# Two masked slots of an attention stage turned into VectorE products, with norm and epsilon steps in other slots

## The chip, the cores and the metric

The kernel runs on one core of a Trainium2 chip. The metric is the device time in microseconds of one execution. TensorE (PE) does the matrix products, VectorE (DVE), ScalarE (ACT) and GpSimd (POOL) the elementwise work, and SyncE (SP) issues most DMAs.

## The reference

```python
x = x + gnn(layernorm(x), adj)       # 16 graphs x 512 nodes x 128, 8 heads of 16
x = x + moe(layernorm(x))            # 8 experts, the top 2 of each token, hidden 341, silu gate

# gnn: scores = q k^T / 4 + log(adj + 1e-6); softmax over keys; times v; @ Wo.T + bo
```

Everything is float32. Since exp(s + log(a)) = exp(s) (a + 1e-6) for a = adj, the adjacency can be put in either as an added logarithm before the exponential or as a factor after it. The kernel uses both ways.

## The kernel before

There are four stages: projections (about the first 80 us), attention with the second norm and the router, the experts (from about 700 us) and the combination. The change touches the attention stage alone.

Attention runs in windows, one for each graph b, by `body(b, n, u, scores, maxima, tail, route, rows)`; u is b mod 2 and picks the buffers. Each window works on several graphs at once: the scores, exponentials and value sums of graph b, the row maxima of graph b+1 (on VectorE), the end of graph b-1 (output projection, residual, second norm), the routing of graph b-2, and the scatter of the rows of graph b-3. The first windows and the last ones lack some of these; the 12 from graph 3 to graph 14 have all of them.

A window has 16 slots. A slot is a key tile `kt = s % 8 // 2` for two pairs of heads, 128 keys by 2 x 512 queries. Slots 0 to 7 are for one group of four heads, 8 to 15 for the other. Every engine has its own program, written in the same order of slots, each in order, and they are held together by semaphores only:

- TensorE, slot s: in masked slots four products of a scaled identity with the high and low part of log(adj + eps) into the score banks `ST[0]`, `ST[1]` (L1052); then two score products (L1058), of which each needs its bank read by the exponential of the slot before; two score products for the maxima of graph b+1 (L1072), which need VectorE's reduction of two slots before; in even slots the value sums of slot s-4 (L1018). Small work stands in single slots: turning the maxima (L1027) in 3 and 11, turning the values (L1032) in 5 and 13, the output projection (L1111) in 9, the ranks in 11, turning the normed rows (L1148) in 15.
- ScalarE: two exponentials per slot into `ex[:, s % RING]` (L796), and behind them the small work of the slot: Ln of adj (`log_mask`, L770 and L773) in 4 and 5, deviation of the second norm (`invert`, L735 and L739) in 11 and 12, the norm itself (L756) in 13.
- VectorE: a reduction of 128x1024 in every slot (L960). In slots of `DVE_SLOTS` it multiplies the exponentials by adj + eps (L967). It also splits the logarithm in slot 6 (L842), takes the residual and statistics in 9 and 10 (L872, L879, L884), and the norm's shift in 12 (L889).
- GpSimd: in `POOL_SLOTS` it multiplies the exponentials by an adj to which it has added eps before (L690, and L714 for the addition); eight indirect DMAs scatter rows (L700) in slots 0, 1, 4, 4, 5, 5, 8, 9.

Masked slots are those of neither list, so before they are 0, 1, 4, 8, 9 and 12: key tile 0, and half of key tile 2. The value sums of a slot pair wait for both slots' products. The even and odd half of a slot on VectorE are written (s, 0) and (s, 1).

Of the kernel before, what the change touches and what calls it, by code (L numbers as in the profile page):

```python
# [64 lines left out]
DVE_SLOTS = (5, 13)  # L65
# [52 lines left out]
def place(nc, ctx):  # L118
# [16 lines left out]
    m.mask = sb("log_adj_T", [P, 2, 2, 2, NODES], F32R)  # L135
# [396 lines left out]
def stage_attention(nc, ctx, m, adj_d, qk_d, rows_d, w13_d, w2_d):  # L532
# [20 lines left out]
    whole = sb("log_adj_whole", [P, 2, NODES])  # L553
# [127 lines left out]
    def gpsimd(pool):  # L681
# [22 lines left out]
        def body(b, n, u, scores, maxima, tail, route, rows):  # L704
            v, nv = 1 - u, n + u
            for s in range(SLOTS):
                if scores and s in POOL_SLOTS:
                    product(b, u, s)
                for i, at in enumerate(SCATTER_SLOTS):
                    if rows and s == at:  # L710
                        scatter(b - 3, 1 - u, i)
                if maxima and s == 5:
                    wait_alone(pool, m, adj_loaded[v], 16 * nv + 16)
                    pool.tensor_scalar(adj[:, v, 1::2, :], adj[:, v, 1::2, :], ADJ_EPS, 1.0,  # L714
                                       ALU.add, ALU.mult).then_inc(adj_ready, 1)
# [4 lines left out]
    def scalar(act):  # L720
# [31 lines left out]
        def norm(c, cn, cu):  # L752
            wait_alone(act, m, scattered[cu], 16 * TILES * TOP * cn)
            wait_alone(act, m, shift_ready, c + 1)
            for t in range(TILES):
                last = act.activation(xn[:, cu, t, 0:HID], m.x[:, c * TILES + t, :], ACT.Identity,  # L756
                                      bias=minus_mean[:, t:t + 1], scale=rstd[:, t:t + 1])
            last.then_inc(xn_ready, 1)
# [7 lines left out]
        def log_mask(b, n, u, k):  # L766

            if k == 0:
                wait_alone(act, m, adj_loaded[u], 16 * n + 16)
                act.activation(mask[:, u, 0, :, :], adj[:, u, 0::2, :], ACT.Ln, bias=eps[:, 0:1])  # L770
            if k == 1:
                wait_alone(act, m, mask_ready, b)
                act.activation(whole[:, :, :], adj[:, u, 0::2, :], ACT.Ln, bias=eps[:, 0:1]  # L773
                               ).then_inc(log_whole, 1)
# [8 lines left out]
        def body(b, n, u, scores, maxima, tail, route, rows):  # L783
            for s in range(SLOTS):
# [32 lines left out]
                if s == 13 and tail:  # L817
                    norm(b - 1, n - (1 - u), 1 - u)
# [4 lines left out]
                if s in (11, 12) and tail:  # L823
                    invert(b - 1, s - 11)
# [6 lines left out]
    def vector(dve):  # L831
# [8 lines left out]
        def split_log(b, u):  # L840
            dve.wait_ge(log_whole, b + 1)
            dve.tensor_tensor(mask[:, u, 1, :, :], whole[:, :, :],  # L842
                              mask[:, u, 0, :, :].bitcast(F32), ALU.subtract
# [108 lines left out]
        def body(b, n, u, scores, maxima, tail, route, rows):  # L952
            for s in range(SLOTS):

                for half in (0, 1):
# [7 lines left out]
                    if half == 1 and scores and s in DVE_SLOTS:  # L963
                        if s == DVE_SLOTS[0]:
                            wait_alone(dve, m, adj_loaded[u], 16 * n + 16)
                        wait_alone(dve, m, exp_ready, EXPS * b + 2 * s + 2)
                        dve.scalar_tensor_tensor(  # L967
                            ex[:, s % RING, :, :],
                            adj[:, u, s % HALF // 2, :].unsqueeze(1).to_broadcast([P, 2, NODES]),
                            ADJ_EPS, ex[:, s % RING, :, :], ALU.add, ALU.mult).then_inc(made_dve, 1)  # L970
# [12 lines left out]
                    if tail and (s, half) in STATS_AT:  # L983
                        norm_stats(b - 1, STATS_AT.index((s, half)))
                    if maxima and (s, half) == (10, 1):
# [5 lines left out]
                    if tail and s == 12 and half == 0:  # L991
                        norm_shift(b - 1)
# [4 lines left out]
    def tensor(pe):  # L997
        def body(b, n, u, scores, maxima, tail, route, rows):
            v, nv = 1 - u, n + u

            def values(vb, vu, s):
# [9 lines left out]
                elif s in MASK_SLOTS:  # L1011
                    pe.wait_ge(exp_ready, EXPS * vb + 2 * s + 2)
# [23 lines left out]
            for s in range(SLOTS):  # L1036
                if scores:
# [10 lines left out]
                    for h in (0, 1):  # L1048
                        if masked:
                            wait_pos(pe, exp_ready, EXPS * b + 2 * s + h - 1)  # L1050
                            for part in (0, 1):
                                pe.matmul(ST[h], ident4[:, :], mask[:, u, part, kt // 2, :],  # L1052
# [88 lines left out]
                if s == 15 and tail:  # L1141
# [4 lines left out]
                    pe.wait_ge(xn_ready, b)  # L1146
# [426 lines left out]
```

## Time and profile before

| | |
|---|---|
| median of 3 runs | 1067.48 us (1062.83 to 1068.44) |
| the profiled execution | 1064.56 us, its span 1062.8 us |
| mean granted clock of TensorE | 0.923 |
| busy in the span | PE 892.1, DVE 808.3, POOL 680.7, ACT 561.7 us |

In a row of the timeline the first number is the start in us from the span's start, the second how long the group took; then engine, line, operation, written and read tiles, and how many instructions were merged. In brackets is the idle time of the engine ahead of it, and what ended it. Busy time of an engine includes time in which an instruction had begun and could not proceed.

### The profile page before, as it was taken

To read this page: it belongs to the slowest core of one execution; us is meant where nothing else is said; L and a number is where in the kernel's file an instruction comes from. 1 tells how busy PE (TensorE), PEld (TensorE's weight loads), DVE (VectorE), ACT (ScalarE), POOL (GpSimd) and SP (SyncE) were. 2 spreads that over 40 slices of the span, in tenths; PEclk is the share of its full clock that TensorE was granted. 3 is DMA by queue.
4 is the path that set the end of the run, shared out by engine and by line. 5 is a ranking of instruction groups with operands and counts; after the bars stand their busy time and mean duration, and the time that the engine had idled before them with its cause. 6 is when DMAs were issued, how large, how long until landed. Compare 5 with 4: busy or idle time off the path is not lost. (4 is left out here: it accounts for less than half of the span.)

```text
span 1062.8 us, 21786 instructions
## 1 busy us (share of the span) xinstructions
PE 892.1 (84%) x5634; PEld 556.6 (52%) x5634; DVE 808.3 (76%) x1791; ACT 561.7 (53%) x1181; POOL 680.7 (64%) x479
## 2 busy tenths in 40 slices
PE   5866999999989988999899989618999999999800
PEld 3542334444444443444344434218999999999800
DVE  7968768888778778777887783247888988998746
ACT  6541646777666667675767676403333333333334
POOL 4540656687788788877887888652555555555534
PEclk9995879999999999999999999758999999999955
DMA  5985122134223331323132210036777777777367
GB/s 180 331 278 183 64 77 94 52 101 111 86 61 105 90 100 55 113 88 95 60 114 85 71 61 19 25 118 197 217 215 215 223 216 213 218 221 218 124 223 255
DMA packets 76740, 148.13 MB, mean 139 GB/s; under 512 B 17312, under 2 KB 38560, under 8 KB 74656
## 3 DMA queue, kind: packets, MB, share of 16 engines
q1 hardware_dynamic: 68000, 129.73, 40.9%
q0 software_dynamic: 8704, 17.97, 4.8%
q8 instruction: 16, 0.26, 0.1%
q14 instruction: 20, 0.16, 0.1%
HBM read 106.99 MB, written 40.13 MB: 138 GB/s over the span
## 5 line engine op out<-in xcount | busy, mean ns | idle before, releaser
L690 POOL TENSOR_TENSOR weights<-weights,adj_T 128x1024 f32<-128x1024 f32 x128 | 306.2, 2415 | 124.6 <-ACT weights L796 123.3
L796 ACT ACTIVATE weights<-psum 128x512 f32<-128x512 f32 x512 | 277.7, 595 | 185.4 <-PE psum L1058 183.9
L960 DVE TENSOR_REDUCE minus_max<-psum 128x2 f32<-128x1024 f32 x256 | 307.9, 1218 | 78.4 <-PE psum L1072 76.9
L1239 POOL DMA_INDIRECT outs_by_choice<-block_out,row_of_result x144 | 158.7, 1102 | 141.7 <-issue 61.0
L1058 PE MATMUL psum<-q_stack,k_stack 50*128 50x512 f32 x512 | 163.3, 515 | 21.3 <-ACT weights L796 19.7
L1355 PE MATMUL psum<-block_T_parts,w_parts 128*128 128x256 f32 x1296 | 175.8, 290 | 4.1 <-DVE block_T_parts L1266 2.9
L1355 PEld LDWEIGHTS psum<-block_T_parts,w_parts 128*128 128x128 f32 x1296 | 160.7, 192 | 13.4 <-DVE block_T_parts L1266 8.1
L700 POOL DMA_INDIRECT rows_by_expert<-xn,row_index x128 | 136.8, 1069 | 34.5 <-issue 31.6
L1018 PE MATMUL psum<-weights,v_pad 128*32 128x512 f32 x1024 | 141.8, 627 | 16.1 <-POOL weights L690 16.0
L1058 PEld LDWEIGHTS psum<-q_stack,k_stack 50*128 50x128 f32 x512 | 63.3, 189 | 169.6 <-ACT weights L796 114.1
L1072 PE MATMUL psum<-k_stack,q_stack 48*128 48x512 f32 x512 | 130.8, 442 | 11.7 <-DVE minus_max L960 8.8
L1052 PE MATMUL psum<-log_adj_T,four_ident 128*128 128x512 f32 x384 | 124.2, 448 | 6.4 <-ACT weights L796 5.4
L1383 ACT COPY block_T<-psum 128x256 f32<-128x256 f32 x72 | 26.8, 372 | 181.5 <-PE psum L1344 174.8
L1368 PE MATMUL psum<-weights 128*128 128x128 f32 x864 | 108.4, 275 | 0.6 <-DVE weights L1296 0.6
L1368 PEld LDWEIGHTS psum<-weights 128*128 128x128 f32 x864 | 102.1, 192 | 0.8 <-DVE weights L1296 0.7
L1052 PEld LDWEIGHTS psum<-log_adj_T,four_ident 128*128 128x128 f32 x384 | 67.3, 202 | 55.8 <-ACT weights L796 44.5
L1296 DVE TENSOR_TENSOR weights<-weights,psum 128x768 f32<-128x768 f32 x72 | 68.7, 954 | 3.1 <-ACT weights L1391 2.6
L1072 PEld LDWEIGHTS psum<-k_stack,q_stack 48*128 48x128 f32 x512 | 56.8, 199 | 18.8 <-DVE minus_max L960 12.9
L1391 ACT ACTIVATE weights<-psum 128x768 f32<-128x768 f32 x72 | 58.7, 816 | 2.0 <-PE psum L1355 2.0
L1018 PEld LDWEIGHTS psum<-weights,v_pad 128*32 128x32 f32 x1024 | 20.5, 110 | 65.1 <-issue 38.5
L1470 DVE SCALAR_TENSOR_TENSOR results_of_choices<-results_of_choices,gates 128x128 f32<-128x128 f32 x64 | 28.1, 500 | 24.2 <-ACT results_of_choices L1460 24.1
L1344 PE MATMUL psum<-ident,block_rows 128*128 128x128 f32 x144 | 28.0, 277 | 20.1 <-DMA block_rows<-rows_by_expert 20.1
(143 smaller groups left out, 1062.9 us busy)
## 6 DMA issues: line engine op xcount, KB each, us to landing
qk_parts_dram<-weights SPq DMA_DIRECT2D x16, 1024.0 KB, 5.0
adj_T<-adjT SPq DMA_DIRECT2D x16, 1024.0 KB, 5.1
w_block<-w SPq DMA_DIRECT2D x36, 384.0 KB, 3.2
weights<-w SPq DMA_DIRECT2D x72, 192.0 KB, 2.6
weights<-w SPq DMA_DIRECT2D x36, 384.0 KB, 3.4
q_stack<-qk_parts_dram SPq DMA_DIRECT2D x192, 64.0 KB, 2.2
k_stack<-qk_parts_dram SPq DMA_DIRECT2D x192, 64.0 KB, 2.2
block_rows<-rows_by_expert SPq DMA_DIRECT2D x72, 130.0 KB, 3.0
```

What stands on the lines that cost most here:

```text
L690: pool.tensor_tensor(ex[:, s % RING, :, :], ex[:, s % RING, :, :], adj[:, u, s % HALF // 2, :].unsqueeze(1).to_broadcast([P, 2, NODES]), A ...
L700: pool.indirect_dma_start(rows_d[:, :], bass.IndirectOffsetOnAxis(ap=pos2[:, cu, t, k:k + 1], axis=0), xn[:, cu, t, :], None).then_inc(sca ...
L796: act.activation(ex[:, s % RING, h, :], ST[h], ACT.Exp, scale=DH ** -0.5).then_inc(exp_ready, 1)
L960: dve.tensor_reduce(mx[:, 2 * (1 - u) + g, col:col + HALF + 1:HALF], SM[s % 2], AX.X, ALU.max, negate=True).then_inc(max_done, 1)
L1018: last = pe.matmul(OT[32 * head:32 * head + 32, :], vp[:, vu, t, g * GROUP + head, :], ex[:, (s + j // 2) % RING, j % 2, :], start=(t == 0 ...
L1052: pe.matmul(ST[h], ident4[:, :], mask[:, u, part, kt // 2, :], start=(part == 0), stop=False)
L1058: pe.matmul(ST[h], ks[row:row + ROWS + SHIFTS, buf, pair, kt * P:(kt + 1) * P], qs[row:row + ROWS + SHIFTS, buf, pair, :], start=not maske ...
L1072: last = pe.matmul(SM[s % 2][:, h, :], qs[row:row + ROWS, buf, pair, qt * P:(qt + 1) * P], ks[row:row + ROWS, buf, pair, :], start=True, s ...
L1239: pool.indirect_dma_start(outs_d[:, :], bass.IndirectOffsetOnAxis(ap=dest[:, q, t:t + 1], axis=0), yr[:, q, t, :], None).then_inc(y_out[q] ...
L1296: dve.tensor_tensor(hid[:, q % 2, :, :], act1[:, q % 2, :, :], H[q % 2][:, :, BLOCK:2 * BLOCK], ALU.mult).then_inc(hid_ready, 1)
L1355: last = pe.matmul(H[q % 2][:, t, a * BLOCK:(a + 1) * BLOCK], w13_parts[:, q % 2, w, c:c + P], xT_parts[:, q % 2, x, :], start=(i == 0), s ...
L1368: last = pe.matmul(Y[:, t2 * P:(t2 + 1) * P], hid[:, (q - 1) % 2, t, t2 * P:(t2 + 1) * P], w2[:, (q - 1) % DEEP, t, :], start=(t == 0), st ...
```

## The change

- `DVE_SLOTS` goes from (5, 13) to (4, 5, 12, 13), so slots 4 and 12 are no longer masked. The masks are kept for slots 0, 1, 8 and 9 (key tile 0) alone, and Ln, its second pass and the split cover one tile instead of two.
- VectorE's products stand at (5, 0) for slot 4, (6, 0) for slot 5, (13, 0) for slot 12 and (13, 1) for slot 13. Before they stood at (5, 1) and (13, 1).
- The two steps of the deviation go to slot 10 of ScalarE, the shift to (10, 1) of VectorE; the norm is done as two tiles in slot 12 and two in slot 13.
- GpSimd adds eps for graph b in slot 1 of its own window instead of slot 5 of the window before.

```diff
-DVE_SLOTS = (5, 13)
+DVE_SLOTS = (4, 5, 12, 13)
+PRODUCT_AT = {(5, 0): 4, (6, 0): 5, (13, 0): 12, (13, 1): 13}
...
-    m.mask = sb("log_adj_T", [P, 2, 2, 2, NODES], F32R)
+    m.mask = sb("log_adj_T", [P, 2, 2, NODES], F32R)
...
-                if maxima and s == 5:
-                    wait_alone(pool, m, adj_loaded[v], 16 * nv + 16)
-                    pool.tensor_scalar(adj[:, v, 1::2, :], adj[:, v, 1::2, :], ADJ_EPS, 1.0,
+                if scores and s == 1:
+                    wait_alone(pool, m, adj_loaded[u], 16 * n + 16)
+                    pool.tensor_scalar(adj[:, u, 1::2, :], adj[:, u, 1::2, :], ADJ_EPS, 1.0,
                                        ALU.add, ALU.mult).then_inc(adj_ready, 1)
...
-        def norm(c, cn, cu):
-            wait_alone(act, m, scattered[cu], 16 * TILES * TOP * cn)
-            wait_alone(act, m, shift_ready, c + 1)
-            for t in range(TILES):
+        def norm(c, cn, cu, k):
+            if k == 0:
+                wait_alone(act, m, scattered[cu], 16 * TILES * TOP * cn)
+                wait_alone(act, m, shift_ready, c + 1)
+            for t in (2 * k, 2 * k + 1):
...
-                act.activation(mask[:, u, 0, :, :], adj[:, u, 0::2, :], ACT.Ln, bias=eps[:, 0:1])
+                act.activation(mask[:, u, 0, :], adj[:, u, 0, :], ACT.Ln, bias=eps[:, 0:1])
...
-                if s == 13 and tail:
-                    norm(b - 1, n - (1 - u), 1 - u)
+                if s in (12, 13) and tail:
+                    norm(b - 1, n - (1 - u), 1 - u, s - 12)
...
-                if s in (11, 12) and tail:
-                    invert(b - 1, s - 11)
+                if s == 10 and tail:
+                    invert(b - 1, 0)
+                    invert(b - 1, 1)
...
-                    if half == 1 and scores and s in DVE_SLOTS:
-                        if s == DVE_SLOTS[0]:
+                    if scores and (s, half) in PRODUCT_AT:
+                        at = PRODUCT_AT[s, half]
+                        if at == DVE_SLOTS[0]:
                             wait_alone(dve, m, adj_loaded[u], 16 * n + 16)
-                        wait_alone(dve, m, exp_ready, EXPS * b + 2 * s + 2)
+                        wait_alone(dve, m, exp_ready, EXPS * b + 2 * at + 2)
...
+                    if tail and (s, half) == (10, 1):
+                        norm_shift(b - 1)
                     if maxima and (s, half) == (10, 1):
                         low_part(b + 1, 0)
...
-                    if tail and s == 12 and half == 0:
-                        norm_shift(b - 1)
...
-                            for part in (0, 1):
-                                pe.matmul(ST[h], ident4[:, :], mask[:, u, part, kt // 2, :],
+                            for part in (0, 1):
+                                pe.matmul(ST[h], ident4[:, :], mask[:, u, part, :],
...
-                    pe.wait_ge(xn_ready, b)
+                    pe.wait_ge(xn_ready, 2 * b)
```

## Rows read from the trace of the kernel before

**Rows 1.** Page, first part: busy us, share of the span, instructions.
```profile
PE 892.1 (84%) x5634; PEld 556.6 (52%) x5634; DVE 808.3 (76%) x1791; ACT 561.7 (53%) x1181; POOL 680.7 (64%) x479
```

**Rows 2.** Busy by stage: PE, PEld, DVE, ACT, POOL; last clock, DMA.
```profile
110.00:640.00 530.00, 488.73 (x2796) 219.15 (x2796) 416.66 (x770) 355.72 (x753) 407.05 (x230) 0.96 0.28 83
```

**Rows 3.** TensorE timeline, ends of three windows; then clock in one.
```profile
207.90 0.66 PE L1148 MATMUL psum<-ident,xn 128*128 128x128 f32 x4
...
243.01 0.66 PE L1148 MATMUL psum<-ident,xn 128*128 128x128 f32 x4
...
638.86 0.66 PE L1148 MATMUL psum<-ident,xn 128*128 128x128 f32 x4
...
353.00:354.00 1.00, 1.00 (x4) 0.50 (x4) 0.00 (x0) 0.00 (x0) 1.00 (x2) 0.50 0.39 131
```

**Rows 4.** Groups of instructions by line and shape, of what is touched.
```profile
L1052 PE MATMUL psum<-log_adj_T,four_ident 128*128 128x512 f32 x384 | 124.2, 448 | 6.4 <-ACT weights L796 5.4
L967 DVE SCALAR_TENSOR_TENSOR weights<-adj_T,weights 128x1024 f32<-128x1024 f32 x32 | 40.9, 1280 | 0.0
L842 DVE TENSOR_TENSOR log_adj_T<-log_adj_whole,log_adj_T 128x1024 fp32r<-128x1024 f32 x16 | 23.0, 1439 | 0.0
L770 ACT ACTIVATE log_adj_T<-adj_T,adj_eps 128x1024 fp32r<-128x1024 f32 x16 | 18.4, 1151 | 6.7 <-DMA adj_T<-adjT 6.7
L714 POOL TENSOR_SCALAR adj_T<-adj_T 128x1024 f32<-128x1024 f32 x16 | 20.1, 1254 | 12.5 <-DMA adj_T<-adjT 11.4
```

**Rows 5.** Timeline of one window, TensorE, VectorE and ScalarE.
```profile
213.86 0.51 PE L1058 MATMUL psum<-q_stack,k_stack 50*128 50x512 f32 x2
...
229.63 1.23 DVE L960 TENSOR_REDUCE minus_max<-psum 128x2 f32<-128x1024 f32 x1 [0.74 <-PE psum L1072]
...
232.38 1.06 PE L1018 MATMUL psum<-weights,v_pad 128*32 128x512 f32 x8 [1.02 <-POOL weights L690]
233.50 0.37 DVE L884 BATCH_NORM_AGGREGATE ln_mean_var<-ln_stats 128x2 f32<-128x6 f32 x4
233.92 1.09 ACT L796 ACTIVATE weights<-psum 128x512 f32<-128x512 f32 x2 [1.61 <-PE psum L1058]
...
237.40 0.56 PE L1058 MATMUL psum<-q_stack,k_stack 50*128 50x512 f32 x2
...
239.67 1.65 ACT L756 ACTIVATE xn<-x_all,ln_minus_mean_rstd,ln_rstd 128x128 f32<-128x128 f32 x4 [0.66 <-DVE ln_minus_mean_rstd L889]
...
241.86 0.98 PE L1058 MATMUL psum<-q_stack,k_stack 50*128 50x512 f32 x2 [1.06 <-ACT weights L796]
```

**Rows 6.** Timeline of VectorE and GpSimd where two operations meet.
```profile
118.54 3.00 DVE L842 TENSOR_TENSOR log_adj_T<-log_adj_whole,log_adj_T 128x1024 fp32r<-128x1024 f32 x1
...
133.24 5.66 POOL L690 TENSOR_TENSOR weights<-weights,adj_T 128x1024 f32<-128x1024 f32 x2 [2.75 <-ACT weights L796]
133.35 3.34 DVE L967 SCALAR_TENSOR_TENSOR weights<-adj_T,weights 128x1024 f32<-128x1024 f32 x1
...
223.14 1.74 POOL L700 DMA_INDIRECT rows_by_expert<-xn,row_index  x1 [0.30 <-issue]
...
234.80 4.73 POOL L690 TENSOR_TENSOR weights<-weights,adj_T 128x1024 f32<-128x1024 f32 x2
...
238.99 0.56 DVE L889 SCALAR_TENSOR_TENSOR ln_minus_mean_rstd<-ln_mean_var,ln_rstd 128x4 f32<-128x4 f32 x1
```

**Rows 7.** The same engines in slots 6 and 13 of one window.
```profile
225.42 1.21 DVE L842 TENSOR_TENSOR log_adj_T<-log_adj_whole,log_adj_T 128x1024 fp32r<-128x1024 f32 x1
226.22 1.32 POOL L714 TENSOR_SCALAR adj_T<-adj_T 128x1024 f32<-128x1024 f32 x1
...
240.94 1.21 DVE L967 SCALAR_TENSOR_TENSOR weights<-adj_T,weights 128x1024 f32<-128x1024 f32 x1
242.08 2.34 DVE L960 TENSOR_REDUCE minus_max<-psum 128x2 f32<-128x1024 f32 x2
...
242.36 4.74 POOL L690 TENSOR_TENSOR weights<-weights,adj_T 128x1024 f32<-128x1024 f32 x2 [2.83 <-ACT weights L796]
```

More of the change, by code:

```diff
@@ L552, in stage_attention @@
     eps = sb("adj_eps", [P, 1])
-    whole = sb("log_adj_whole", [P, 2, NODES])
+    whole = sb("log_adj_whole", [P, NODES])
     osb = sb("values_T", [P, NODES])
@@ L704, in body @@
         def body(b, n, u, scores, maxima, tail, route, rows):
-            v, nv = 1 - u, n + u
             for s in range(SLOTS):
@@ L769, in log_mask @@
                 wait_alone(act, m, adj_loaded[u], 16 * n + 16)
-                act.activation(mask[:, u, 0, :, :], adj[:, u, 0::2, :], ACT.Ln, bias=eps[:, 0:1])
+                act.activation(mask[:, u, 0, :], adj[:, u, 0, :], ACT.Ln, bias=eps[:, 0:1])
             if k == 1:
                 wait_alone(act, m, mask_ready, b)
-                act.activation(whole[:, :, :], adj[:, u, 0::2, :], ACT.Ln, bias=eps[:, 0:1]
+                act.activation(whole[:, :], adj[:, u, 0, :], ACT.Ln, bias=eps[:, 0:1]
                                ).then_inc(log_whole, 1)
@@ L841, in split_log @@
             dve.wait_ge(log_whole, b + 1)
-            dve.tensor_tensor(mask[:, u, 1, :, :], whole[:, :, :],
-                              mask[:, u, 0, :, :].bitcast(F32), ALU.subtract
+            dve.tensor_tensor(mask[:, u, 1, :], whole[:, :],
+                              mask[:, u, 0, :].bitcast(F32), ALU.subtract
                               ).then_inc(mask_ready, 1)
@@ L962, in body @@
                                           ALU.max, negate=True).then_inc(max_done, 1)
-                    if half == 1 and scores and s in DVE_SLOTS:
-                        if s == DVE_SLOTS[0]:
+                    if scores and (s, half) in PRODUCT_AT:
+                        at = PRODUCT_AT[s, half]
+                        if at == DVE_SLOTS[0]:
                             wait_alone(dve, m, adj_loaded[u], 16 * n + 16)
-                        wait_alone(dve, m, exp_ready, EXPS * b + 2 * s + 2)
+                        wait_alone(dve, m, exp_ready, EXPS * b + 2 * at + 2)
                         dve.scalar_tensor_tensor(
-                            ex[:, s % RING, :, :],
-                            adj[:, u, s % HALF // 2, :].unsqueeze(1).to_broadcast([P, 2, NODES]),
-                            ADJ_EPS, ex[:, s % RING, :, :], ALU.add, ALU.mult).then_inc(made_dve, 1)
+                            ex[:, at % RING, :, :],
+                            adj[:, u, at % HALF // 2, :].unsqueeze(1).to_broadcast([P, 2, NODES]),
+                            ADJ_EPS, ex[:, at % RING, :, :], ALU.add, ALU.mult).then_inc(made_dve, 1)
                     if route and s == 1:
@@ L1010, in values @@
                     pe.wait_ge(exp_ready, EXPS * vb + 2 * (s + 1) + 2)
-                elif s in MASK_SLOTS:
-                    pe.wait_ge(exp_ready, EXPS * vb + 2 * s + 2)
+                elif s in DVE_SLOTS:
                     pe.wait_ge(made_dve, N_DVE * vb + DVE_SLOTS.index(s + 1) + 1)
```

## The prediction

> **What bounds the kernel now.** I read the page first. TensorE is the busiest engine, with 84% of the span [rows 1], but that is a mean over stages, so the second view is the busy time by stage. In the 530 us in which the attention windows run, TensorE is busy 488.7, VectorE 416.7, GpSimd 407.1 and ScalarE 355.7 [rows 2]. Three engines stand near three quarters or above at once. What such a stage gains is decided by the order in which they hand work to each other, not by the sum of any one.
>
> The third view is the timeline. The last TensorE work of a window is L1148. From the first row to the last are 12 windows in 430.96 us, 35.9 us each; the change acts on each of these in the same way [rows 3]. The first took 35.11, the other eleven 36.0 on average, since seven of them are long. In the long ones the clock is at half for some 3 to 4 us just after the L1148 transposes: the row shows 0.50, the lower of the two levels (1.2 GHz of 2.4). It falls after a gap of over 1 us that TensorE spent on ScalarE at slot 15. So low clock costs 35.9 - 35.1 = 0.8 us per window on average.
>
> The fourth view is a window at full clock, slot by slot [rows 5]. TensorE is busy nearly without a gap but for two places: 1.02 us for a GpSimd product at the values of slot 10, and 1.06 us for ScalarE at slot 15, which is late since the four norm activations (1.65) began only after 0.66 of waiting for the shift.
>
> **The change, part by part.** Times are per window unless said.
>
> Masks. Eight of 24 mask products go: L1052 is 124.2 / 384 = 0.323 each [rows 4], so 2.6 us of TensorE work. Not all of that lies on the path: without it slots 4 and 12 wait for the exponentials of the slot before, one half each, as slot 14 does now.
>
> ScalarE. Both logarithms halve from 1.15 [rows 4] to about 0.6 (by their size); 1.1 us is taken from the exponentials of slots 5 and 6, which ScalarE runs without a pause there.
>
> VectorE. Two products of 128x1024 come in. Unhindered the operation takes 1.21 [rows 7], from its start to that of the next 1.14, so 2.3. The split of the logarithm halves, from 1.21 [rows 7] to 0.65. Net +1.7, and VectorE's share goes from 28.2 (416.66 / 530 x 35.9) to 29.9.
>
> In the stretch from slot 5 to slot 10 VectorE gets one product more and half a split less, +0.57. It starts 0.45 sooner, as slot 5 comes sooner, and it absorbs the 0.74 that it waits for before the reduction of slot 9 today [rows 5]. I take the aggregate of the deviation (L884) to end 0.6 sooner than today's 20.0 us after slot 2 (233.50 + 0.37 - 213.86) [rows 5].
>
> Deviation in slot 10. Logarithm and power now stand on ScalarE behind the exponentials of slot 10. They wait for L884, and the exponentials of slot 11 are queued behind them, as then are the scores of slot 12. Today slot 11's exponentials start 0.05 after L884 ends (233.92) [rows 5]. With about 0.5 for two small activations behind it, they start at 19.4 + 0.5 = 19.9 against 20.06. So the 1.02 us that TensorE waits for GpSimd in slot 10 is turned into a wait for ScalarE in slot 11. If VectorE ran 1 us later than I take it, that wait would cost 1 us.
>
> Norm in two halves. The shift is ready by slot 12, so the 0.66 us wait goes, and each half of 0.83 lies in a slot. Exponentials 14 and 15 come about 1.0 sooner after slot 13.
>
> Epsilon. The addition on GpSimd, 1.05 to 1.33 [rows 4, 7], leaves the stretch from slot 5 to slot 10 in which GpSimd runs without pause and goes to slot 1, into the time that it stands idle before the product of slot 2 (2.75 in one window, of rows 6, less the scatters that come later; if that cover were gone, each product of the window would come 1.3 later). The adjacency is loaded a window ahead, so that wait is empty. SP's queue waits for the same products as now; N_DVE in its wait changes with the number of products. The smaller buffers cost nothing. No DMA is added.
>
> These together, if nothing collides: the slots up to 13 gain 0.3, the norm 1.0, and 0.7 is given back, for two reasons. VectorE's two products now follow each other in slot 13, and the reduction that TensorE's slot 0 waits for comes 1.14 later than now [rows 7]; and the shift in slot 10 falls into a GpSimd product (below). That is -0.6, a window of 34.5. The bounds of this sum are 0 and -3.6 (all of the mask work and the whole 1.02).
>
> **The collision.** What speaks against the change is what two engines do to each other. The logarithm's split at 118.54 took 3.00 instead of 1.21; the VectorE product at 133.35 took 3.34, and the GpSimd pair around it 5.66 instead of 4.73 [rows 6]. In both cases a GpSimd product had just begun; VectorE waited until it ended, ran 1.1, and the second GpSimd product waited for that. The small shift L889 stood until the GpSimd pair of 234.80 ended (239.53 against 239.55), and the scatter at 223.14 was held by a VectorE product: 1.74 instead of 0.96 [rows 6]. All are operations with two inputs in SBUF. The Trainium skill has this rule (SBUF — State Buffer, Who interferes with whom): a VectorE instruction with two SBUF inputs contends with a GpSimd instruction that reads SBUF, and the one that issues first keeps the pair until it is done. The trace agrees, with 3.34 against 1.21.
>
> In today's windows nothing big collides. The split of 225.42 meets a scatter and the epsilon addition (1.32 instead of 1.05); the product of 240.94 ends at 242.15, and GpSimd's product starts at 242.36 [rows 7]. That is a margin of 0.2 us. With the change VectorE has two products in a row there, from about 3.8 to 6.1 us after slot 13 starts, while GpSimd's slot 14 product is released about 4.1 after it (exponentials sooner by the norm's 1.0, 242.36 - 237.40 = 4.96 today) [rows 5, 7]. It then stands in wait during the first product, and takes the turn before the second, just as VectorE took its turn between two GpSimd products in rows 6. The second VectorE product waits 4.73 / 2 = 2.4, then the reduction of slot 14, then TensorE's slot 0, which needs that reduction before its maxima and the product for its values. I take the whole 2.4; ends 0 and 2.4. The window is 34.5 + 2.4 = 36.9.
>
> The low clock is worth 0 to 1.6 in a window. TensorE has less work and more gaps, but a low clock costs nothing while it waits for VectorE. I take half of today's mean, 0.4: 37.3.
>
> Sum: 12 x (37.3 - 35.9) = +17. Of the four other attention windows two have no scatters and one has no maxima, so masks and logarithms are gain there: 0.5 each, -2. The result is +15 on the profiled execution's own 1064.56, of which 1.8 lie outside its span: 1080. That execution lies 3 us under the median of the runs, 1067.48; I leave this difference in the range. Less than 0.5% is what a measurement of this kernel can't tell from nothing.
>
> **Rivals.**
> - No collision (0.28). VectorE keeps its turn over both products, or GpSimd is released only after the second begins. Window 34.5 + 0.4 = 34.9: 12 x -1.0 - 2 = -14, 1051. For it: no row shows VectorE with two such operations in a row against a waiting GpSimd. Against it: L842 got in between two GpSimd products that stood back to back. It decides for faster once GpSimd's slot 14 product comes behind the second product.
> - TensorE is what counts, and the 2.6 + 1.0 mostly come through (0.08): -2.5 a window, 1033. Against it: GpSimd's and VectorE's work of 28 to 30 us in a window and their forced order.
> - Two collisions (0.12). Product 5 and the split stand in slot 6, GpSimd's slot 6 product is 1.3 sooner without the epsilon addition, and starts just ahead of the split; the split waits 2.0 and L884, slot 11 and all behind are late by that. Window 39.3, +39: 1103.
> - The collision comes in about half of the windows, since GpSimd, held by VectorE's products, arrives late in every second (0.12): about 36, so 1065, no change.
>
> **How the numbers follow.** The forecast has 0.40. Faster: 0.28 + 0.08 = 0.36. Same: 0.12. Slower: 0.40 + 0.12 = 0.52. The range goes from just under the case without collision, 1045, to the double one, 1105. It leaves out the TensorE case and the tails. The likeliest case's own range is 1070 to 1092.
>
> **What would show it.** Right: L967 in slot 13 with one of its two at about 3.5 us in most windows, L960 behind it late, and TensorE's L1072 of slot 0 waiting for it; L884 at 19.4 us after slot 2, slot 11's exponentials behind L739; no wait for GpSimd at slot 10. Wrong: L967 at 1.2 throughout and windows under 35.5; or L842 at about 2.6, and then the double collision. The forecast fails too if low clock vanishes or doubles, 0.4 to 1.2 a window.

## The result and the profile after

| | before | after |
|---|---|---|
| median of the runs | 1067.96 us (1062.83 to 1072.17, 4 runs) | 1159.34 us (1147.84 to 1175.72, 4 runs) |
| profiled span | 1062.8 us | 1150.2 us |
| granted TensorE clock, mean | 0.923 | 0.848 |

Two of the four runs of the changed kernel (1175.72 and 1166.66) fell into a slower state, and the ratio, 1.077 with a 95% interval of 1.068 to 1.086, is taken from the other two, whose mean of 1149.9 is 82 us above the median before; the medians of the table are 91 us apart. The forecast was slower, at 1080; the measured time lies far above its range of 1045 to 1105.

The first look is at the page and at the busy time by stage of the changed kernel (after the length: PE, PEld, DVE, ACT, POOL, then clock, DMA share and GB/s).

```profile
PE 930.1 (81%) x5506; PEld 561.8 (49%) x5506; DVE 894.4 (78%) x1823; ACT 545.6 (47%) x1181; POOL 702.5 (61%) x479
```

```profile
110.00:640.00 530.00, 449.13 (x2275) 190.59 (x2275) 428.89 (x679) 289.28 (x639) 362.13 (x194) 0.83 0.26 72
```

TensorE has 128 instructions fewer and is busy 38 us longer [rows 1]. The granted clock of the stretch fell from 0.96 to 0.83 [rows 2]: what it does takes longer. The 12 windows that went from 207.90 to 638.86 before [rows 3] are these now:

```profile
223.42 0.66 PE L1150 MATMUL psum<-ident,xn 128*128 128x128 f32 x4
...
723.45 0.66 PE L1150 MATMUL psum<-ident,xn 128*128 128x128 f32 x4
```

They take 500.03 us, 41.7 each in place of 35.9. That is 69 of the 87 us by which the span grew; 15.5 more come before the first of them, 3 behind the last. From the clock column, (1 - clock) / 0.5 x length, the windows hold 14.0 us at half clock on average, against 1.8 before. This time at half clock is called low clock from here on.

The groups that answer to rows 4:

```profile
L970 DVE SCALAR_TENSOR_TENSOR weights<-adj_T,weights 128x1024 f32<-128x1024 f32 x64 | 122.8, 1939 | 0.1
L1054 PE MATMUL psum<-log_adj_T,four_ident 128*128 128x512 f32 x256 | 87.2, 468 | 2.0 <-ACT weights L797 1.4 <-DMA q_stack<-minus_max_parts 0.6
L844 DVE TENSOR_TENSOR log_adj_T<-log_adj_whole,log_adj_T 128x512 fp32r<-128x512 f32 x16 | 31.8, 1989 | 0.0
L714 POOL TENSOR_SCALAR adj_T<-adj_T 128x1024 f32<-128x1024 f32 x16 | 17.6, 1100 | 12.6 <-DMA adj_T<-adjT 11.5
L771 ACT ACTIVATE log_adj_T<-adj_T,adj_eps 128x512 fp32r<-128x512 f32 x16 | 11.3, 709 | 7.0 <-DMA adj_T<-adjT 7.0
```

The mean of a VectorE product is 1.94, not 1.21, and the split, on half the elements, takes 1.99 where one without a wait takes 0.68. The time for which VectorE was held is (1.94 - 1.21) x 64 = 47 us and (1.99 - 0.68) x 16 = 21 us, or 2.9 and 1.3 a window. The epsilon addition fell from 1.25 to 1.10: it meets nothing in slot 1.

Both collisions in one window, VectorE and GpSimd, then VectorE's reduction and TensorE's maxima behind them:

```profile
375.36 5.29 POOL L691 TENSOR_TENSOR weights<-weights,adj_T 128x1024 f32<-128x1024 f32 x2
375.88 2.56 DVE L844 TENSOR_TENSOR log_adj_T<-log_adj_whole,log_adj_T 128x512 fp32r<-128x512 f32 x1
378.37 3.47 DVE L962 TENSOR_REDUCE minus_max<-psum 128x2 f32<-128x1024 f32 x3
379.63 0.49 PE L1074 MATMUL psum<-k_stack,q_stack 48*128 48x512 f32 x2 [1.31 <-DVE minus_max L962]
...
393.21 5.67 POOL L691 TENSOR_TENSOR weights<-weights,adj_T 128x1024 f32<-128x1024 f32 x2 [4.41 <-ACT weights L797]
393.38 6.58 DVE L970 SCALAR_TENSOR_TENSOR weights<-adj_T,weights 128x1024 f32<-128x1024 f32 x2
399.88 2.34 DVE L962 TENSOR_REDUCE minus_max<-psum 128x2 f32<-128x1024 f32 x2
401.15 0.80 PE L1074 MATMUL psum<-k_stack,q_stack 48*128 48x512 f32 x2 [5.16 <-DVE minus_max L962]
```

In slot 6 GpSimd's product began 0.5 ahead of the split, and the split is held for 1.9. In slot 13 GpSimd's product began 0.2 ahead; the first VectorE product waits for it, GpSimd's second waits for that, and VectorE's second waits for GpSimd's second: 6.6 us for 2.3 us of work. That order is the rarer one: in ten of the 12 windows VectorE's first product began first and the pair took 4.5. In this window TensorE stands for 5.16 us. The clock around the first of the two waits:

```profile
378.00:379.00 1.00, 0.32 (x2) 0.01 (x2) 1.00 (x2) 0.65 (x2) 1.00 (x1) 1.00 0.61 152
...
382.00:383.00 1.00, 1.00 (x6) 0.20 (x8) 0.90 (x4) 1.00 (x2) 0.88 (x1) 0.50 0.20 67
...
388.00:389.00 1.00, 1.00 (x8) 0.00 (x0) 0.96 (x3) 0.79 (x3) 0.80 (x1) 0.50 0.04 8
```

TensorE was busy 0.32 of the microsecond at 378 and waited on until 379.6. Shortly after, the clock stands at 0.50, which is 1.2 GHz, with TensorE fully busy, for about 10 us. Before, such a stretch lasted 3 to 4 us, and the 12 windows held six of them.

### The profile page after: what moved, and what is told of

It is laid out like the page before. It is cut to its first block and busy times, and to the rows that moved or that the text cites. A ratio compares the mean times of both kernels' runs of the same rounds, so it can differ in the third digit from the quotient of the medians.

```text
span 1150.2 us, 21597 instructions
## 1 busy us (share of the span) xinstructions
PE 930.1 (81%) x5506; PEld 561.8 (49%) x5506; DVE 894.4 (78%) x1823; ACT 545.6 (47%) x1181; POOL 702.5 (61%) x479
## 3 DMA queue, kind: packets, MB, share of 16 engines
q1 hardware_dynamic: 68000, 129.73, 39.1%
## 5 line engine op out<-in xcount | busy, mean ns | idle before, releaser
L691 POOL TENSOR_TENSOR weights<-weights,adj_T 128x1024 f32<-128x1024 f32 x128 | 336.3, 2643 | 187.5 <-ACT weights L797 187.0
L1074 PE MATMUL psum<-k_stack,q_stack 48*128 48x512 f32 x512 | 145.6, 504 | 63.7 <-DVE minus_max L962 61.4
L1060 PE MATMUL psum<-q_stack,k_stack 50*128 50x512 f32 x512 | 175.6, 576 | 24.2 <-ACT weights L797 24.2
L1020 PE MATMUL psum<-weights,v_pad 128*32 128x512 f32 x1024 | 170.4, 744 | 14.4 <-DVE weights L970 10.9
L1060 PEld LDWEIGHTS psum<-q_stack,k_stack 50*128 50x128 f32 x512 | 67.5, 210 | 188.1 <-ACT weights L797 113.1
L701 POOL DMA_INDIRECT rows_by_expert<-xn,row_index x128 | 131.4, 1026 | 37.8 <-issue 33.2
L970 DVE SCALAR_TENSOR_TENSOR weights<-adj_T,weights 128x1024 f32<-128x1024 f32 x64 | 122.8, 1939 | 0.1
L1074 PEld LDWEIGHTS psum<-k_stack,q_stack 48*128 48x128 f32 x512 | 64.4, 230 | 79.8 <-DVE minus_max L962 60.4
L1054 PE MATMUL psum<-log_adj_T,four_ident 128*128 128x512 f32 x256 | 87.2, 468 | 2.0 <-ACT weights L797 1.4
L1054 PEld LDWEIGHTS psum<-log_adj_T,four_ident 128*128 128x128 f32 x256 | 48.1, 216 | 48.7 <-issue 25.8
```

Of the source, the lines that this page charges most:

```text
L691: pool.tensor_tensor(ex[:, s % RING, :, :], ex[:, s % RING, :, :], adj[:, u, s % HALF // 2, :].unsqueeze(1).to_broadcast([P, 2, NODES]), A ...
L701: pool.indirect_dma_start(rows_d[:, :], bass.IndirectOffsetOnAxis(ap=pos2[:, cu, t, k:k + 1], axis=0), xn[:, cu, t, :], None).then_inc(sca ...
L970: dve.scalar_tensor_tensor(ex[:, at % RING, :, :], adj[:, u, at % HALF // 2, :].unsqueeze(1).to_broadcast([P, 2, NODES]), ADJ_EPS, ex[:, a ...
L1020: last = pe.matmul(OT[32 * head:32 * head + 32, :], vp[:, vu, t, g * GROUP + head, :], ex[:, (s + j // 2) % RING, j % 2, :], start=(t == 0 ...
L1054: pe.matmul(ST[h], ident4[:, :], mask[:, u, part, :], start=(part == 0), stop=False)
L1060: pe.matmul(ST[h], ks[row:row + ROWS + SHIFTS, buf, pair, kt * P:(kt + 1) * P], qs[row:row + ROWS + SHIFTS, buf, pair, :], start=not maske ...
```

## The experiments

"Window" is the mean of the same 12 windows, "low" the mean low clock in each, both from the profiled execution. The row of before has the medians that stood beside the experiments. "Plain" is an operation that reads one tensor in SBUF (the on-chip memory of the engines). e4, e9, e13 and e14 leave the adjacency factor out in slots 4, 5, 12 and 13, and e9, e13 and e14 the subtraction of the split; they are for timing alone.

| run | median us | ratio (95%) | window | low |
|---|---|---|---|---|
| before | 1064 to 1066 | | 35.9 | 1.8 |
| after | 1159 | 1.077 (1.068 to 1.086) | 41.7 | 14.0 |
| e1 masks' part alone | 1084 | 1.018 (1.013 to 1.023) | 36.6 | 5.0 |
| e2 norm's part alone | 1108 | 1.040 (1.035 to 1.046) | 39.3 | 6.6 |
| e12 epsilon alone | 1052 | 0.990 (0.985 to 0.994) | 34.8 | 1.7 |
| e3 after, epsilon back | 1136 | 1.062 (1.055 to 1.070) | 40.6 | |
| e4 after, plain products | 1100 | 1.034 (1.028 to 1.040) | 38.5 | 7.8 |
| e9 and plain split | 1072 | 1.005 (1.001 to 1.008) | 37.0 | |
| e13 and plain shift | 1063 | 0.998 (0.995 to 1.001) | 35.9 | 7.3 |
| e14 and idle mask work | 1100 | 1.031 (1.027 to 1.034) | 38.1 | 7.2 |
| e7 after, moved, plain shift | 1096 | 1.027 (1.023 to 1.032) | 37.6 | 6.7 |
| e8 and epsilon back | 1082 | 1.017 (1.010 to 1.024) | 36.1 | 3.4 |
| e11 and earlier product | 1115 | 1.047 (1.043 to 1.051) | 39.1 | 4.7 |
| e6 e1 with idle mask work | 1111 | 1.041 (1.036 to 1.046) | 37.9 | 3.5 |
| e5 e2 with plain shift | 1062 | 0.997 (0.995 to 1.000) | 35.5 | 2.0 |
| e10 and earlier product | 1054 | 0.988 (0.985 to 0.992) | 35.0 | 0.9 |
| e15 and epsilon in slot 1 | 1055 | 0.990 (0.988 to 0.993) | 35.1 | 1.2 |

The profiled executions of e3 (1150.1) and e9 (1080.8) took 15 and 9 us more than the medians of their runs, so no low clock is given for them, and their windows are to be read with care.

**The three parts by themselves.** The theory was that collisions and the low clock behind them make the loss; the rivals were ScalarE's wait in slot 10, and the lost mask work as such.

e1:

```diff
-DVE_SLOTS = (5, 13)
+DVE_SLOTS = (4, 5, 12, 13)
+PRODUCT_AT = {(5, 0): 4, (6, 0): 5, (13, 0): 12, (13, 1): 13}
...
-                act.activation(mask[:, u, 0, :, :], adj[:, u, 0::2, :], ACT.Ln, bias=eps[:, 0:1])
+                act.activation(mask[:, u, 0, :], adj[:, u, 0, :], ACT.Ln, bias=eps[:, 0:1])
...
-                    if half == 1 and scores and s in DVE_SLOTS:
+                    if scores and (s, half) in PRODUCT_AT:
+                        at = PRODUCT_AT[s, half]
```

> The kernel before with only the masks' part of the change: VectorE products for slots 4, 5, 12, 13, half logarithms; norm, deviation, shift and epsilon stay where they were. Theory A (collisions of VectorE's two-input operations with GpSimd's products make gaps in TensorE, and the low clock that follows them makes most of the loss; low clock was 13 us a window after, 1.6 before): epsilon in slot 5 shields the split in slot 6, and the norm in one piece releases GpSimd's slot 14 product 1 us later, so at most one collision is left; 1065 to 1100, with under 60 us of low clock in the attention windows. Theory B (the deviation in slot 10 and the waits on it cause the loss): 1050 to 1065. Theory C (TensorE's lost mask work alone lets the clock fall): 1130 or more, as after.

e2:

```diff
-                if s == 13 and tail:
-                    norm(b - 1, n - (1 - u), 1 - u)
+                if s in (12, 13) and tail:
+                    norm(b - 1, n - (1 - u), 1 - u, s - 12)
...
-                if s in (11, 12) and tail:
-                    invert(b - 1, s - 11)
+                if s == 10 and tail:
+                    invert(b - 1, 0)
+                    invert(b - 1, 1)
...
+                    if tail and (s, half) == (10, 1):
+                        norm_shift(b - 1)
...
-                    if tail and s == 12 and half == 0:
-                        norm_shift(b - 1)
```

> The kernel before with only the norm's part: deviation and shift in slot 10, norm in two halves. Theory A: no product is added, GpSimd's slot 14 product comes up to 1 us sooner and may stand against the VectorE product of slot 13 now and then; 1050 to 1075. Theory B: ScalarE's wait in slot 10 costs 1 us or more a window and the clock follows: 1090 or more. Theory C: as before, 1055 to 1070.

e12:

```diff
-                if maxima and s == 5:
-                    wait_alone(pool, m, adj_loaded[v], 16 * nv + 16)
+                if scores and s == 1:
+                    wait_alone(pool, m, adj_loaded[u], 16 * n + 16)
```

> The kernel before with epsilon in slot 1 of its own window alone. Theory A: GpSimd's slot 6 product starts 1.3 sooner, and the split in slot 6 (still 1.2 us of work) stands against it: 1085 to 1130. If the addition's place only frees GpSimd: 1045 to 1062.

e1 fell into its range, but by another way: in the full windows its products took 1.21 each, unhindered; its split took 1.2 (0.68 when free, so held 0.5) and its shift 1.2 (0.1 when free, held 1.1). One window at full clock took 34.4 us, less than the 35.1 of before; six had 6.7 to 6.8 us of low clock and took 37.2 to 37.5, three had 5.1 and took 36.4, and two had 2.1 and took 35.5. So in these 12 windows low clock is what stands out, with little held: TensorE was busy 395.8 us in them, as against 395.3 before, though it did 96 mask products fewer. But they hold only 8 of the 18 us by which e1's span grew; 5 come ahead of them, where a pair of products took 6.6 and the split 2.9 and 2.6, and 5 behind them. No run gives e1 at a steady clock. e12 fell into the range of the other case, in which the move only frees GpSimd: it is 14 us faster. The split starts 0.7 us ahead of GpSimd's slot 6 product there, for without VectorE's slot 4 product it comes early enough. What collides in slot 6 of the full windows thus takes two parts of the change, of which neither does it alone.

e2 missed theory A's range. It has the time of theory B, but not its cause. The shift, 128 partitions by 4 elements, is what stands:

```profile
391.03 5.20 DVE L891 SCALAR_TENSOR_TENSOR ln_minus_mean_rstd<-ln_mean_var,ln_rstd 128x4 f32<-128x4 f32 x1 [0.60 <-ACT ln_rstd L739]
396.15 0.27 DVE L852 TENSOR_TENSOR minus_max_parts<-psum,minus_max_parts 16x128 fp32r<-16x128 f32 x1
```

```profile
390.52 0.96 POOL L700 DMA_INDIRECT rows_by_expert<-xn,row_index  x1 [0.30 <-issue]
391.50 4.69 POOL L690 TENSOR_TENSOR weights<-weights,adj_T 128x1024 f32<-128x1024 f32 x2
```

These are VectorE and GpSimd of e2. The shift was begun at 391.03, ahead of both GpSimd products, and ended at 396.2 with them. TensorE then waited 2.75 us for the next reduction. In all full windows it took 4.5 to 5.2. In the changed kernel it took 0.16 to 0.39: there GpSimd had to wait between its products for the exponentials of slot 11.

**e5: the same part with a plain shift.**

```diff
-            dve.scalar_tensor_tensor(minus_mean[:, :], mv[:, :, 0], -1.0, rstd[:, :],
-                                     ALU.mult, ALU.mult).then_inc(shift_ready, 1)
+            for t in range(TILES):
+                last = dve.tensor_scalar(minus_mean[:, t:t + 1], mv[:, t, 0:1], rstd[:, t:t + 1],
+                                         -1.0, ALU.mult, ALU.mult)
+            last.then_inc(shift_ready, 1)
```

> The norm's part alone, as in the earlier run, but the shift is made by four operations with one tensor in SBUF and a pointer scalar, in place of one operation with two tensors in SBUF. Theory A1 (the shift's 128x4 operation stood 4.7 to 5.2 us behind both of GpSimd's slot 10 and 11 products, and that is the loss of the norm's part): the shift takes under 0.6 in all, no wait, and the time falls from 1108 to 1050 to 1070. Theory B1 (ScalarE's wait for the deviation in slot 10 is the loss): 1100 or more still.

The group of the four operations in e5:

```profile
L892 DVE TENSOR_SCALAR ln_minus_mean_rstd<-ln_mean_var,ln_rstd 128x1 f32<-128x1 f32 x64 | 9.2, 207 | 9.6 <-ACT ln_rstd L739 9.6
```

0.21 each, and 0.58 from the start of the first to the end of the fourth, since they overlap. The kernel is 46 us faster than e2. ScalarE's wait in slot 10 is still there (theory B1 falls): nine of the 12 windows take 34.2 to 35.0, which is better than the 35.1 of a full-clock window before. No cost of the deviation in slot 10 is seen.

**Undoing parts of the change.**

e3 puts epsilon back (as e12, reversed).

> The changed kernel with epsilon back in slot 5 of the window before. Theory A: the addition again stands between the scatters and GpSimd's slot 6 product, the split of slot 6 meets no product and takes 0.7 in place of 2.6, one of two collisions goes and with it about half of the low clock: 1090 to 1120. Theories B and C: no change against after, 1150 to 1170.

A miss: 1136. The split came down from 2.6 to 1.2 in nearly all windows (still 0.5 over its free 0.68), as expected, but now the shift took 4.5 to 4.8 in 11 of the 12 windows, behind GpSimd's two products. One collision was exchanged for another.

e4:

```diff
-                        dve.scalar_tensor_tensor(
-                            ex[:, at % RING, :, :],
-                            adj[:, u, at % HALF // 2, :].unsqueeze(1).to_broadcast([P, 2, NODES]),
-                            ADJ_EPS, ex[:, at % RING, :, :], ALU.add, ALU.mult).then_inc(made_dve, 1)
+                        dve.tensor_reduce(scrap[:, 2 * DVE_SLOTS.index(at):2 * DVE_SLOTS.index(at) + 2],
+                                          ex[:, at % RING, :, :], AX.X, ALU.max
+                                          ).then_inc(made_dve, 1)
```

> The changed kernel with each of the four VectorE products replaced by a maximum over the same 128x1024 tile, which has one input in SBUF and no second one; the factor of the adjacency is left out for slots 4, 5, 12 and 13. Same place, same waits, about the same 1.2 us of VectorE. Theory A: these no longer meet GpSimd; the split in slot 6 is left: 1060 to 1110, VectorE's operation at 1.2 throughout. Theories B and C, and the theory that VectorE simply has too much work: as after, 1150 to 1170.

As theory A has it: the products took 1.21. But the split that is left now stood for both of GpSimd's products, 4.7 in place of 2.56. GpSimd and VectorE of e4 in slot 6:

```profile
382.94 4.68 POOL L692 TENSOR_TENSOR weights<-weights,adj_T 128x1024 f32<-128x1024 f32 x2
```

```profile
383.50 4.69 DVE L845 TENSOR_TENSOR log_adj_T<-log_adj_whole,log_adj_T 128x512 fp32r<-128x512 f32 x1
```

e9, on top of it:

```diff
-            dve.tensor_tensor(mask[:, u, 1, :], whole[:, :],
-                              mask[:, u, 0, :].bitcast(F32), ALU.subtract
+            dve.tensor_reduce(mask[:, u, 1, :], whole[:, :].unsqueeze(2), AX.X, ALU.max
                               ).then_inc(mask_ready, 1)
```

> The changed kernel in which nothing big of VectorE reads two tensors in SBUF: the four products are a maximum over the same tile, and the split of the logarithm is a copy by a reduction over one element (the factor of the adjacency in four slots and the subtraction in the low part are left out). The same order, waits and number of operations. Theory A (collisions and the low clock behind them are the whole loss): 1040 to 1065, windows near 34.5 at full clock. Theory D (VectorE's added work, or the deviation in slot 10, costs by itself): stays at 1080 or more, with operations of 1.2 us throughout. With products alone it gave 1100 and the split stood 4.7.

A miss by 7 us of the range of theory A, 1072: the shift still took 3.6 to 3.9 in five of the 12 windows.

e13, with the shift of e5 as well:

> As the run without two-input operations (1072), and the shift too by operations with one tensor in SBUF, so that nothing of VectorE but the small marking of the choices reads two tensors in SBUF (the factor in four slots and the subtraction in the split are left out). That run's shift stood 3.6 us in some windows. Theory A: 1055 to 1068, since these windows go from 37.7 to about 34 to 36. If the shift there was hidden: 1072 again.

Three steps, 1159 to 1100 to 1072 to 1063. In each VectorE reads tiles of the same size, in the same place and with the same waits, but one tensor from SBUF in place of two. The split writes as much as before; the shift becomes four operations. The plain product also writes two columns and not the whole tile, and no run separates that from the second input. The groups of e9, for the products and the split:

```profile
L970 DVE TENSOR_REDUCE scrap<-weights 128x2 f32<-128x1024 f32 x64 | 76.0, 1208 | 0.1
L845 DVE TENSOR_REDUCE log_adj_T<-log_adj_whole 128x512 fp32r<-128x512 f32 x16 | 10.8, 674 | 0.0
```

1.21 and 0.67, without a wait. So the loss against e13, 96 us by the medians (87 from the mean of 1149.9), is from the collisions and what follows them. All parts of the change without collisions are level with the kernel before (0.998), VectorE's added 1.7 us of work among them; as e12 gains by itself, that does not show each part to be free.

What follows the collisions can be read from the 12 windows of before, after and e13, in this order:

```profile
208.00:639.00 431.00, 395.35 (x2305) 178.67 (x2306) 338.55 (x661) 291.58 (x625) 346.94 (x205) 0.98 0.30 87
```

```profile
223.00:723.00 500.00, 429.33 (x2210) 184.73 (x2210) 411.68 (x685) 279.12 (x624) 363.65 (x205) 0.83 0.27 75
```

```profile
211.00:642.00 431.00, 396.31 (x2209) 170.89 (x2209) 358.85 (x723) 279.70 (x626) 334.54 (x205) 0.90 0.30 87
```

After and e13 do the same matrix products. TensorE was busy 33 us longer in after, 2.8 a window, as it ran at half clock for more of the time, and stood 36 us longer, 3.0 a window.

**Does idle work hold the clock?** e14 is e13, and e6 is e1, each with this:

```diff
                         if not masked:
                             wait_pos(pe, exp_ready, EXPS * b + 2 * s + h - 1)
+                            if s in (4, 12):
+                                for part in (0, 1):
+                                    pe.matmul(ST[h], ident4[:, :], mask[:, u, part, :],
+                                              start=True, stop=True)
```

> The masks' part alone (it gave 1084, with low clock of 5.5 us a window), and in slots 4 and 12 TensorE does the four mask products again into the score banks ahead of the scores, which then start the bank anew; the result is unchanged, TensorE's work is that of the kernel before. Theory C1 (with the mask products gone, TensorE's clock falls more; the low clock eats the gain): low clock back to about 1.6 us a window and 1060 to 1070. Theory D1 (the loss is VectorE's added work): 1084 or more.

> The same, and TensorE does the mask products of slots 4 and 12 again into the score banks ahead of the scores, which start the bank anew: 2.6 us more of work in a window and no other difference. Theory C2 (the removed work is why the clock falls): low clock goes from about 9 us a window to under 3 and the time stays or falls in spite of the work, 1040 to 1065. Theory E (the clock falls for the waits for VectorE and ScalarE; the work is not what counts): low clock as without it, and 1.5 to 2.6 us a window more, 1085 to 1105.

e6 told nothing sure: low clock fell from 5.0 to 3.5 us a window, but later slots let the split run into GpSimd's product (2.55 where e1 had 1.2), and it is slower. e14 has no such collision. The work came back and the clock did not: 7.2 us of low clock against 7.3, and 2.2 us more a window, which is theory E's number. So in e13 the missing work is not what lets the clock fall; for e1 the record leaves it open. What is left is how TensorE's waits lie; no run isolates that, and why e13 with the same mean window as before holds 7.3 us of low clock in place of 1.8 stays open.

**Placing the products otherwise.** e7 is after with the plain shift and

```diff
-PRODUCT_AT = {(5, 0): 4, (6, 0): 5, (13, 0): 12, (13, 1): 13}
+PRODUCT_AT = {(5, 0): 4, (6, 0): 5, (12, 0): 12, (13, 0): 13}
```

> The changed kernel with VectorE's product for slot 12 at (12, 0), for slot 13 at (13, 0), and the shift by operations with one tensor in SBUF. Theory A: in slot 13 only one product is left and it begins ahead of GpSimd's slot 14 product; the pair no longer takes 4.5 or 6.6; the split in slot 6 still collides (2.6). 1085 to 1115. If slot 13's collision was of no weight: 1140 or more.

e8 is e7 with epsilon back in slot 5:

> As the run with moved products and the other shift, and epsilon back in slot 5 of the window before, so that the split is shielded too. Theory A: no collision is left, low clock at most that of the masks' part alone (5.5 us a window): 1045 to 1080, the best chance of a version faster than the kernel before. Theory B: the deviation in slot 10 still costs, 1090 or more.

e11 is e8 with the product of slot 13 behind `normalise(b, 0, 1)` at (12, 1), ahead of the reduction of slot 13:

> All parts of the change with epsilon back in slot 5, the plain shift, VectorE's product for slot 12 at (12, 0) and that for slot 13 at the end of (12, 1). Against the run that gave 1082, whose slot 13 product took 2.0 to 3.2, theory A expects 1.2 there and 1045 to 1070. If it stays at 1080, the collisions left are not what holds it.

e7 came as expected: the slot 13 product took 1.2 in eight of the 12 windows and 2.8 in four, the split 2.56, and the time is 64 us less than after. e8 is 1.6 us over its range. With the split held for 0.5 alone, products of slot 13 took 2.0 to 3.2 in 11 of the 12 windows. e11 was to mend that and made it worse, 3.16 to 3.19 in every one. VectorE and GpSimd of e11 in slot 13:

```profile
403.44 1.91 DVE L853 SCALAR_TENSOR_TENSOR weights<-adj_T,weights 128x1024 f32<-128x1024 f32 x1
405.89 3.17 DVE L853 SCALAR_TENSOR_TENSOR weights<-adj_T,weights 128x1024 f32<-128x1024 f32 x1
```

```profile
405.63 5.63 POOL L691 TENSOR_TENSOR weights<-weights,adj_T 128x1024 f32<-128x1024 f32 x2 [1.38 <-ACT weights L798]
```

The product of slot 12 was held 0.7 by GpSimd's slot 11 product, and with that the product of slot 13 came 0.26 us late. So the place ahead of the reduction did not bring it in front. With epsilon in slot 5, neither of the two places tried keeps this product clear of GpSimd's.

**Versions that are faster than both, by about 1%.** e10 is e5 with VectorE's slot 13 product ahead of the reduction; e15 is e10 with epsilon in slot 1.

> The norm's part with the plain shift (it gave 1062), and VectorE's product for slot 13 moved from behind the reduction of slot 13 to ahead of it, so that it starts 1.2 us sooner and ahead of GpSimd's slot 14 product. Theory A: the three windows of 38 to 39 us, of which one held a product of 3.33, come down to the 34.4 of the others: 1048 to 1058. If those windows have another cause: 1060 or more.

> The kernel before with the norm's part, the plain shift, VectorE's slot 13 product ahead of the reduction of slot 13, and epsilon in slot 1: the two parts of the change that gained (1054 and 1052), the masks as they were. If the gains add, 34.5 and 34.0 of 35.9 in a window: 1038 to 1048. If the epsilon addition no longer shields the split in slot 6, or VectorE bounds it: 1050 to 1060.

e10 gives 0.988 (0.985 to 0.992); its products took 1.22 in every window. Of e5's three long windows one of 39.5 us, with 10 us of low clock, is still there without any product held, so that one had another cause. e15 did not add the gains: 0.990, as each alone. Its 12 windows are 35.1 with nine near 34.5, no better than e10's. Why the gains do not add was not tested. Epsilon alone (e12, 1052) and e10 (1054) are the best versions found, both without the masks' part, which is the title of the change.

## Why the prediction was right in direction and wrong in size

- *TensorE's work, the halved logarithms, VectorE's +1.7.* L1054 is 87.2 / 256 = 0.34 each, and 128 are gone. The logarithm took 0.71, not 0.6, and the split 0.68 alone. With nothing held (e13), VectorE's larger share shows no net loss.
- *Deviation in slot 10 turns one wait into another, at no price.* Right. In e8, whose split is not held long, the last `bn_aggr` ends 19.6 us after slot 2 (19.4 forecast) and slot 11's exponentials start at 20.05 (19.9). In after it ends at 20.9 and the exponentials start at 21.4, both 1.3 to 1.4 later, in a window whose split waited for 1.9.
- *If nothing collides: -0.6, bounds 0 and -3.6.* The shortest windows of e13 are 34.3 with 4.1 us of low clock. Within after, windows of 36.5 us hold 3.7 and one of 51.2 holds 32.8, so a microsecond of low clock costs about 0.5 (an estimate from two windows that differ in collisions too; the full-clock window of e1 against its long ones, which hold the same operations for as long, gives (37.4 - 34.4) / 6.7 = 0.45). By it, e13's would be 32.2 at full clock, -2.9 from 35.1. So the term was too small; its bounds held. It shows in no time, since low clock took it back: e13's mean window is 35.9, as before.
- *One collision of 2.4 in slot 13, all of it.* The place, the order (each engine takes a turn), the margin of 0.2 and the price of a turn were right. GpSimd's product began 3.5 to 4.2 us after slot 13's scores, forecast 4.1, and the pair took 4.5, so 2.2 of wait. "All of it" held only in part: behind a pair of 4.5 TensorE's longest stands for the reduction were 2.6 to 2.8, others 1.1 to 1.4. Where GpSimd came first it was 6.6 and two waits, which no case had.
- *The split in slot 6, put aside as the rival with 0.12.* This is the step at which the choice of the case failed. The split took over 2.5 in 11 of the 14 windows from 160 us on; in the other three the product of slot 5, just ahead of it, took 2.25 and so was the one held. Both halves of its condition, product 5 just before it and GpSimd 1.3 us sooner, were in the text, and e12 and e1 show that both were needed. Even this rival, at 39.3 a window and 1103, is 49 us short of the 1152 of the profiled execution.
- *The low clock at 0.4 a window.* This step failed by most. It is 14.0 us at half clock, some 7 us a window by the 0.5 above, where the term was 0.4 and its bounds 0 and 1.6. The prediction named a low clock of over 1.2 as a way for it to fail, and gave it no case. That a low clock costs nothing while TensorE waits for VectorE overlooked what the trace of before had in it: the clock falls behind a wait, so what runs slowly is the work after it. In after, stands of 1.3 to 5.2 us were followed by stretches of low clock of 3 to 20 us; before, stands of 1.1 to 1.2 were followed by 3 to 4 in every second window or so. The length of a stand does not decide it alone: stands of 1.3 in e10 were followed by none.
- *The four other attention windows: -2.* Wrong in sign. Outside the 12 windows the span grew by 18 us, 15.5 of it ahead of them, where one pair of products took 6.6, one 4.5 and one split 2.9.
- *The shift falls in a GpSimd product, at little cost.* True for after (0.16 to 0.39 us), by luck of timing. e2 and e3 show what stood beside it: 4.5 to 5.2 for an operation of 0.1.

Put together, after against e13 is 41.7 - 35.9 = 5.8 a window: 2.8 are the same matrix products at a lower clock, and 3.0 are TensorE standing, of the 4.2 for which VectorE is held. The 6.7 us more of low clock at 0.5 would be 3.4, an estimate near the 2.8.

One reading of the prediction is wrong beside this: it calls all of the operations in its rows 6 ones with two inputs in SBUF. The scatter at 223.14 is not; it is GpSimd's indirect DMA, and what has two inputs there is the VectorE product that held it.

The rule of the Trainium skill (SBUF — State Buffer, Who interferes with whom) on operations with two SBUF inputs is what the plain versions test, and they agree: 1.94 to 1.21 for the product, 4.7 to 0.67 for the split, 5.2 to 0.58 for the shift. The same section says that issue order decides who blocks. For the large products it fits; for the shift of e2 the measurement differs, as it was begun 0.5 us ahead of GpSimd's first product and ended after both. A scatter of GpSimd's was running when it began (until 391.48), and no run shows the same without one. The measurement decides: being begun ahead of the product is no safeguard.

## What to carry to other kernels

An operation that reads two tensors from SBUF is not paid by its size when GpSimd has long products: look up what GpSimd does at the moment it begins, and expect up to one or both of the other engine's products on top. A pointer scalar (one value for each partition) in place of the second tensor turned 5.2 us into 0.58 here. And where TensorE's clock already falls now and then, price a wait not by its length alone but by the work behind it at half clock; here 3.0 us of added waits a window came with 2.8 us of slower work.

## What had not been expected of the hardware

- A 128x4 operation stood 4.5 to 5.2 us behind GpSimd's two products in a row (e2, e3), and e4's split stood 4.7, while the split of after got its turn between the two (2.56) and so did the big operations of rows 6. What makes the difference was not found.
- Low clock of up to 33 us in one window (after), and none at all in 11 of the 12 windows of e10; adding 2.6 us of work to a window of 36 left it where it was (e14).
- Removing 8 of 24 mask products a window left TensorE busy for as long (e1): in the full windows, where nothing held VectorE's products and the split was held 0.5 us, low clock was 5.0 us a window in place of 1.8, and the kernel is 1.8% slower.
